# Queries projected with the head dimension on the partitions, their square sums taken during the projection

## What was changed

The 32 heads are projected with the weights as the stationary operand and 512 tokens as the moving one, so that a head's 128 elements lie on the partitions; only unit 0, which starts before all tokens are normalised, is projected as before and turned during unit 1 (`turn_first`). `q_rows` keeps heads x 128 x tokens, and an iteration loads its queries already turned. ScalarE squares each head's result in the projection, VectorE sums it over partitions in 32-row blocks (a block transpose and a reduction, `sum_head`), and four matmuls with a 0/1 matrix finish the sums (`sum_columns`), which go to DRAM and come back by iteration (`load_sums`). `turn_q`, `square_q` and `sum_q` are gone from the iterations.

```diff
 (SyncE)
-            def store_queries(n, col_of, half, g):
-                for t in range(NT):
-                    sp.wait_ge(acc_free, col_of + t + 1)
-                    for h2 in range(2):
-                        ...
-                        sp.dma_start(dst, src).then_inc(q_stored, 16)
+            def store_queries(n):
+                for h in range(4):
+                    sp.wait_ge(acc_free, 4 * n + h + 1)
+                    sp.dma_start(q_cols[4 * n + h], qst[h]).then_inc(q_stored, 16)
...
+            def load_sums(i):
+                sp.dma_start(ssq, sums_parts[:, i, :]).then_inc(q_summed, 16)
...
             def load_q(b, half):
-                sp.dma_start(qN, q_rows[half, :, b].rearrange("h s g j d -> h s (g j d)")).then_inc(qn_loaded, 16)
+                sp.dma_start(qN.rearrange("p (h s) -> p h s", h=16), q_parts[half][b]).then_inc(qn_loaded, 16)
...
-                    sp.wait_ge(hi_done, 8 * i + 11)
+                    sp.wait_ge(q_lo, 2 * i + 2)
                     load_q(*new)
+                    sp.wait_ge(q_var, i + 1)
+                    load_sums(i + 1)
 (TensorE)
+            def turn_first(t):
+                pe.wait_ge(acc_free, t + 1)
+                for h in range(4):
+                    tr = pe.transpose(first_banks[t][:, h * P:(h + 1) * P], first_rows[:, t, h * P:(h + 1) * P], ident[:])
+                tr.then_inc(q0_turned, 1)
+            def query_columns(n, par, chunks=False):
+                if not chunks:
+                    pe.wait_ge(w_lo, NC * n + NC)
+                for h in range(4):
+                    pe.wait_ge(acc_free, 4 * n - 3 + h)
+                    for q in range(3 * NC):
+                        c, p = divmod(q, 3)
+                        ...
+                        mm = pe.matmul(acc[h], wt[:, par, int(p == 1), c, h * P:(h + 1) * P],
+                                       act[:, 0, int(p == 2), c * UW:(c + 1) * UW], start=(q == 0), stop=(q == 3 * NC - 1))
+                        if chunks and h in (1, 2) and q in (7, 15):
+                            turn_first(2 * (h - 1) + q // 15)
+                    mm.then_inc(acc_done, 1)
+            def sum_columns():
+                pe.wait_ge(acc_free, 32)
+                pe.wait_ge(q_part, 32)
+                ...
+                for h in range(2):
+                    for e in range(2):
+                        r = 64 * h + 32 * e
+                        mm = pe.matmul(sum_rows[r:r + 32, :]..., sel, y[:, :, :, h, :, e]..., start=True, stop=True)
+                mm.then_inc(q_sums, 1)
...
-            def turn_q(i, half, m, par):
-                if half == 0:
-                    pe.wait_ge(qn_loaded, 16 * (i + 1))
-                turn(m, par, [qN[:, (4 * half + j) * P:(4 * half + j + 1) * P] for j in range(4)])
...
             def iteration(i, m, carry=True):
...
                 pe.wait_ge(lo_done, m if carry else m + 1)
+                pe.wait_ge(q_lo, 2 * i - 1)
...
                 scores(a, 0)
...
+                pe.wait_ge(q_lo, 2 * i)
                 scores(a, 2)
-                project(i, vacc[0], 0, 1, 0, 6)
-                turn_q(i, 0, m + 3, 0)
-                project(i, vacc[0], 0, 1, 6, 12)
+                project(i, vacc[0], 0, 1, 0, 12)
...
-                project(i, vacc[1], 1, 1, 12, 18)
-                turn_q(i, 1, m + 7, 0)
-                project(i, vacc[1], 1, 1, 18, 24).then_inc(v_done, 1)
+                project(i, vacc[1], 1, 1, 12, 24).then_inc(v_done, 1)
 (ScalarE)
+            def square(k, h, y):
+                if some(k - 1):
+                    sc.wait_ge(q_turned, k - 1)
+                sc.activation(sq[h % 2], y, ACT.Square).then_inc(q_squared, 1)
...
                 for t in range(NT):
                     sc.wait_ge(acc_done, 4 * n + t + 1)
+                    square(t if second else 4 * n + t, t, acc[t])
                     sc.activation(qst[t], acc[t], ACT.Copy).then_inc(acc_free, 1)
...
-            def square_q(i):
-                sc.wait_ge(qn_loaded, 16 * (i + 1))
-                ...
-                sc.activation(sqq, qN, ACT.Square).then_inc(q_squared, 1)
...
-            def hi_q(m, par, half):
-                hi(m, par, qT[0][:, half * 512:(half + 1) * 512], False)
+            def hi_q(i, half):
+                part_ = slice(half * 512, (half + 1) * 512)
+                sc.wait_ge(qn_loaded, 16 * (i + 1))
+                if some(i):
+                    sc.wait_ge(s_done, 4 * i - 2 + 2 * half)
+                sc.activation(qT[0][:, part_], qN[:, part_], ACT.Copy).then_inc(q_hi, 1)
 (VectorE)
+            def sum_head(k):
+                h = (k + 4) % 8 if k < 8 else k
+                v.wait_ge(q_squared, k + 1)
+                if k:
+                    v.wait_ge(q_part, k)
+                v.transpose(sqt, sq[k % 2]).then_inc(q_turned, 1)
+                v.wait_ge(q_turned, k + 1)
+                v.tensor_reduce(part[:, 16 * h:16 * h + 16], sqt.rearrange("p (a c) -> p a c", c=32), AX, ALU.add
+                                ).then_inc(q_part, 1)
...
-            def sum_q(i):
-                ...
-                v.tensor_reduce(ssq, sqq.rearrange("p (g d) -> p g d", g=8), AX, ALU.add).then_inc(q_summed, 1)
...
-            def lo_q(m, par, half):
-                hi_, dst = (qT[p][:, half * 512:(half + 1) * 512] for p in range(2))
-                lo(m, par, dst, hi_, False)
+            def lo_q(i, half):
+                part_ = slice(half * 512, (half + 1) * 512)
+                v.wait_ge(q_hi, 2 * i + half + 1)
+                v.tensor_tensor(qT[1][:, part_], qN[:, part_], qT[0][:, part_].bitcast(F32), ALU.subtract).then_inc(q_lo, 1)
```

More of the change, by code:

```diff
@@ L48 @@
 M_IT0 = 2 * NT
-M_TAIL = 8 * 16 + 3
+M_TAIL = 6 * 16 + 3
 M_LN2 = M_TAIL + 5
@@ L89, in perceiver @@
         sqk = G[:, 1024:1536]
-        sqq = G[:, 1536:2560]
+        sq = [G[:, 1536 + 512 * k:2048 + 512 * k] for k in range(2)]
+        sqt = G[:, 2560:3072]
+        part = G[:, 6144:6656]
+        sums = G[:, 3840:3968]
+        sel = G[:, 3968:4000]
+        first_rows = spare[:, 0:2048].rearrange("p (t n) -> p t n", t=NT)
+        first_cols = spare[:, 2048:4096].rearrange("p (h t n) -> p h t n", h=4, t=NT)
         sT = G[:, 2560:3072]
@@ L160, in perceiver @@
         oacc = ps[:, 5, 0:256]
+        sum_rows = ps[:, 5, 256:384]
+        first_banks = [ps[:, k, :] for k in (0, 1, 6, 7)]
         x_loaded = [sem(f"x_loaded{t}") for t in range(NT)]
@@ L177, in perceiver @@
         acc_done, acc_free = sem("acc_done"), sem("acc_free")
-        q_stored = sem("q_stored")
+        q_stored, q0_turned, q0_copied = sem("q_stored"), sem("q0_turned"), sem("q0_copied")
+        q_turned, q_part, q_sums, q_sums_read, sums_stored = (sem(n) for n in (
+            "q_turned", "q_part", "q_sums", "q_sums_read", "sums_stored"))
+        q_hi, q_lo, sel_ready = sem("q_hi"), sem("q_lo"), sem("sel_ready")
         k_done, k_squared, k_var, k_rstd, k_normed = (sem(n) for n in (
@@ L292, in by_column @@
             return rows.rearrange("p (a c i) -> p a c i", a=4, c=NC)
+        q_cols = q_rows.rearrange("a h b s g j d -> (a h b s g j d)").rearrange("(h d t) -> h d t", d=DH, t=B * S)
+        q_parts = q_cols.rearrange("(a h) d (b s) -> a b d h s", a=2, b=B)
+        sums_rows = ot_lo.rearrange("p a h b s -> p (a h b s)")[:, 0:P]
+        sums_parts = sums_rows.rearrange("p (i k) -> p i k", k=8)
         block = es.enter_context(nc.Block())
@@ L321, in _, with store_first @@
             sp.dma_start(gts[:, 0:1], gate.partition_broadcast(P)).then_inc(const_loaded, 16)
-            def store_queries(n, col_of, half, g):
-                for t in range(NT):
-                    sp.wait_ge(acc_free, col_of + t + 1)
-                    for h2 in range(2):
-                        src = qst[t].rearrange("p (j h d) -> p j h d", j=2, h=2)[:, :, h2, :]
-                        dst = q_rows[half, h2, 2 * t:2 * t + 2].rearrange("b s g j d -> (b s) g j d")[:, g]
-                        sp.dma_start(dst, src).then_inc(q_stored, 16)
+            def store_queries(n):
+                for h in range(4):
+                    sp.wait_ge(acc_free, 4 * n + h + 1)
+                    sp.dma_start(q_cols[4 * n + h], qst[h]).then_inc(q_stored, 16)
+            def store_first():
+                sp.wait_ge(q0_copied, NT)
+                for h in range(4):
+                    sp.dma_start(q_cols[h], first_cols[:, h].rearrange("p t n -> p (t n)")).then_inc(q_stored, 16)
+            def load_sums(i):
+                sp.dma_start(ssq, sums_parts[:, i, :]).then_inc(q_summed, 16)
             def load_ctx(b):
@@ L347, in _ @@
                     load_ctx(0)
-                store_queries(n, 4 * n, n // 4, n % 4)
+                if n:
+                    store_queries(n)
+                if n == 1:
+                    store_first()
                 if n == 5:
-                    sp.wait_ge(q_stored, 4 * NT * 32)
+                    sp.wait_ge(q_stored, 64 * 5)
```

(198 more changed lines are left out.)

6 lines of the change are left out of this document (removed).

## The computation

```python
def rmsnorm(x, w, eps=EPS):
    var = jnp.mean(xf * xf, axis=-1, keepdims=True)
    return w * (xf * jax.lax.rsqrt(var + eps)).astype(x.dtype)
q = (hidden_states @ q_proj_w.T).reshape(B, Q, 32, 128).transpose(0, 2, 1, 3)
k = (cross_attention_states @ k_proj_w.T).reshape(B, KV, 8, 128).transpose(0, 2, 1, 3)
v = ...
q = rmsnorm(q, q_norm_w)
k = rmsnorm(k, k_norm_w)          # k, v repeated 4 times over the heads
scores = jnp.einsum('bhqd,bhkd->bhqk', q, k) * scale + attention_mask
out = jnp.einsum('bhqk,bhkd->bhqd', softmax(scores), v)
out = out.transpose(0, 2, 1, 3).reshape(B, Q, 4096) @ o_proj_w.T
...
x = x + xattn(layernorm(x), ctx)      # then self-attention, then a mixing block with Sinkhorn steps
```

## The kernel as it stood

| | us |
|---|---|
| median of three runs | 1144.7 |
| the profiled execution's own time | 1145.13 |
| its span in the profile | 1143.3 |
| TensorE busy (matmuls) | 1074.3 (94%) |
| VectorE busy | 805.7 (70%) |
| ScalarE busy | 474.9 (42%) |
| GpSimd busy | 155.6 (14%) |
| share of TensorE in the chain that ended last | 82% |

### One profiled run, no edit

How to read it: one execution, slowest core, us unless ns; L and a number is a source line. 1 busy time by engine, 2 the same in 40 slices (tenths; PEclk the granted TensorE clock), 3 DMA queues, 4 the chain that set the end, 5 groups by cost and what they waited for, 6 DMA issues and landing times.

```text
span 1143.3 us, 17710 instructions
## 1 busy us (share of the span) xinstructions
PE 1074.3 (94%) x6412; PEld 902.8 (79%) x6412; DVE 805.7 (70%) x1837; ACT 474.9 (42%) x991; POOL 155.6 (14%) x162
## 2 busy tenths in 40 slices
PE   5999999999999998999999999999999999989636
PEld 3888888888888887888888878888888878877525
DVE  6754446576678868767668877666628799846998
ACT  4523324354544455545454454434214343422315
POOL 0000000333232232323323220000001000000000
PEclk9999999999999999999999999999999999999778
DMA  9876757234443323243444312699935413000001
GB/s 239 186 167 140 157 125 167 60 92 97 106 109 69 73 69 72 64 98 91 95 106 110 69 38 52 142 218 247 204 70 100 79 20 63 2 14 1 1 1 74
DMA packets 163947, 111.12 MB, mean 97 GB/s; under 512 B 73240, under 2 KB 155800, under 8 KB 163888
## 3 DMA queue, kind: packets, MB, share of 16 engines
q1 hardware_dynamic: 161632, 109.24, 43.7%
q10 hardware_dynamic: 2256, 1.11, 0.4%
HBM read 90.91 MB, written 18.87 MB: 96 GB/s over the span
## 4 chain that ended last, share of the span: by engine, by line
PE 82%; DVE 14%; ACT 2%; issue 1%; DMA 1%; ACTq 0%; POOL 0%; DVEq 0%
PE ps L480 28%; PE ps L537 28%; PE ps L875 8%; PE ps L466 5%; PE ps L548 4%; PE ps L565 3%; DVE wt L1411 2%; DVE small L1951 1%; DVE small L1955 1%; DVE small L1943 1%; DVE small L1947 1%; PE ps L654 1%; DVE small L1939 1%; DVE small L1935 1%; DMA raw<-in_L_xattn_q_proj_w 1%
## 5 line engine op out<-in xcount | busy, mean ns | idle before, releaser
L537 PE MATMUL ps<-wt,act 128*128 128x512 f32 x1536 | 389.2, 396 | 0.0
L480 PE MATMUL ps<-wt,act 128*128 128x512 f32 x1440 | 330.2, 391 | 4.5 <-DVE wt L1411 4.5
L480 PEld LDWEIGHTS ps<-wt,act 128*128 128x128 f32 x1440 | 271.3, 189 | 61.3 <-DVE act L1395 4.8
L537 PEld LDWEIGHTS ps<-wt,act 128*128 128x128 f32 x1536 | 275.9, 188 | 49.4
L1411 DVE TENSOR_TENSOR wt<-raw,wt 128x512 fp32r<-128x512 f32 x192 | 120.0, 684 | 85.7 <-ACT wt L992 85.7
L992 ACT ACTIVATE wt<-raw 128x512 fp32r<-128x512 f32 x192 | 106.5, 624 | 95.9 <-PE ps L480 52.5
L1395 DVE TENSOR_TENSOR act<-ps,act 128x512 fp32r<-128x512 f32 x112 | 75.9, 683 | 78.3 <-ACT act L987 78.3
L1403 DVE STREAM_TRANSPOSE raw<-raw 128x1024 f32<-128x1024 f32 x92 | 108.0, 1218 | 31.6 <-DMA raw<-in_L_xattn_o_proj_w 20.1
L875 PE MATMUL ps<-wt,act 128*128 128x512 f32 x480 | 122.8, 404 | 1.9 <-issue 1.2
L987 ACT ACTIVATE act<-ps 128x512 fp32r<-128x512 f32 x112 | 66.0, 597 | 114.0 <-PE ps L466 113.7
L2102 POOL TENSOR_TENSOR small<-small 128x4 f32<-128x4 f32 (+2 forms) x64 | 70.9, 1110 | 282.8 <-DVE small L1425 213.0
(11 more groups left out here) (149 smaller groups left out, 1086.0 us busy)
## 6 DMA issues: line engine op xcount, KB each, us to landing
xr<-in_ctx SPq DMA_DIRECT2D x64, 256.0 KB, 5.8
raw<-in_L_xattn_o_proj_w SPq DMA_DIRECT2D x32, 512.0 KB, 13.9
raw<-in_L_xattn_q_proj_w SPq DMA_DIRECT2D x28, 512.0 KB, 9.1
q_rows<-G SPq DMA_DIRECT2D x64, 128.0 KB, 3.5
xr<-q_rows SPq DMA_DIRECT2D x16, 512.0 KB
ot_hi<-spare SPq DMA_DIRECT2D x64, 128.0 KB, 3.0
act<-ot_hi SPq DMA_DIRECT2D x32, 256.0 KB, 9.1
raw<-in_L_xattn_k_proj_w SPq DMA_DIRECT2D x8, 512.0 KB, 9.7
```

What stands on the lines that cost most here:

```text
L480: mm = pe.matmul(banks[t], lhs(p == 2, c, t), wt[:, n_slot, int(p == 1), c, :], start=(acc_from and q == 0), stop=(acc_to and q == 3 * NC ...
L537: mm = pe.matmul(bank, src[int(p == 2)][:, c, kt * P:(kt + 1) * P], wt[:, slot, int(p == 1), c, :], start=(q == 0), stop=(q == 3 * NC - 1))
```

## On the chip

The edit saved 1.2% of the run time.

The changed kernel takes 1131.7 us (median of 4 runs, 1128.8 to 1133.6) against 1144.0 us before in the same comparison: a ratio of 0.9882, with a 95% interval of 0.9867 to 0.9896. It is faster by 12.4 us, and the interval allows 11.9 to 15.2 us. The forecast was 1128.5 us.

A forecast was written before the change was run, and what follows sets the result against it. The prediction took TensorE's queue as the limit: 19.0 us of turns leave, 2.4 us of turns and 0.6 us of sum products enter, net 16.0 us off 1144.7 us. It expected 1128.5 us, between 1123 and 1136.

The forecast's parts named there:

- the direction: Whole kernel: chances of 0.89 for faster, 0.06 for the same and 0.05 for slower.
- The bound: Projections and batch loop: TensorE is the limit, so time moves by what leaves or enters its queue.
- the price of a turn: Loop: 128 query transposes leave TensorE's queue at 148 ns each, 19.0 us in all.
- relief and lost fillers: Loop: VectorE and ScalarE each lose about 1 us per iteration, paying for the fillers that TensorE's gaps lose.
- What was added: TensorE's queue gains 16 turns of the first unit's queries, 2.4 us, and short products for the sums, 0.6 us.
- VectorE's 32 square sums: Query projection: some 1.3 us each, four in a unit of 22 us; VectorE comes to 15 to 16 us, which fits.
- The rival: Loop: query load in 256-byte pieces late by 3 us in 15 iterations, about 1174 us; held unlikely, slower 0.05.
- The sum: Whole kernel: net gain of 19.0 - 2.4 - 0.6 = 16.0 us.

The follow-up runs named there:

- the other three traces with the new projection: Changed kernel with idle turns put back (1145.8 us), with squares and sums put back (1135.1 us), and run again without edit (1131.8 us).
- a second comparison: The changed kernel run once more without any edit, beside the kernel before: 1131.8 us, ratio 0.9885 (0.9864 to 0.9907).

## Afterwards

### Why the forecast of the direction was right and its gain too large

**What made the kernel faster.** The time came out 12.4 us lower (1144.0 to 1131.7 us), and the main cause is the 128 query turns that left TensorE's queue: with these turns alone put back, on constant data and with nothing waiting for them, the loop took 496.4 us in place of 483.7 us, and the kernel 1145.8 us, as much as before. These 12.7 us are about three quarters of the 16.3 us that the loop saved. The other quarter is the relief of ScalarE and VectorE: with only their square and sum of the queries put back, the loop took 487.8 us, 4.1 us more. In the eleven of the 16 iterations that nothing else disturbs, the turns put back alone bring back the whole difference (30.35 to 31.28 us) and the squares and sums nothing of it.

**The bound.** That TensorE sets the time in the projections and in the loop held: it is busy for all 40 us from 120 to 160 us and all 100 us from 500 to 600 us, before and after, and its idle time in the whole loop is 5.0 us before and 3.4 us after.

**The step that failed: the price of a turn.** The forecast took a turn at 148 ns, the busy time of the row (19.0 us) over its 128 turns, and so 19.0 us in all. The turns cost 116 ns each where TensorE's queue is full (an iteration of 31.28 us became 30.35 us without eight of them), and 99 ns each over the loop (12.7 us over 128). A row's busy time overlaps with that of its neighbours: the rows of TensorE's products in the loop before add up to 572.9 us, in a loop of 500.0 us, and put back alone, the turns showed the same 19.0 us row and cost 12.7. The row of weight loads of the same turns, 15.8 us (123 ns each), would have been nearer. The Trainium skill's page "Perfetto Trace Analysis", in the section "Identifying the Most-Contended Engine", calls the busy share of matmuls a poor measure of how close a kernel is to its roofline, the most that the engine could do, and would have the weight loads' busy share read instead. This case agrees that the weight loads are the nearer reading, with 15.8 us and 19.0 us against the 14.9 us that 16 full iterations would give; but the page's reason is that pipelined instructions look smaller in a trace, and here the row of the turns was larger than what they cost.

**The step that was half right: relief and lost fillers.** The forecast let the lighter ScalarE and VectorE pay for the fillers that the gaps lose, with no gain left over. The turns had indeed filled waits, 14.9 - 12.7 = 2.2 us of them. But the relief was worth 4.1 us: with square and sum put back, TensorE's weight loads waited 9.7 us for VectorE, and 5.3 us without, for the most part at the scaling of the probabilities. How much of it is ScalarE's square and how much VectorE's sum was not tried. The net 1.9 us went missing from the sum, on the favourable side.

**What was added.** The turning of the first unit's queries was put at 2.4 us; the stage up to the loop grew by 2.0 us. In the other three traces with the new projection this stage ended 0.2 to 0.9 us sooner, because its first product started sooner; from its 85th product on it took 157.0 us in all four, and 155.0 us before. The products of the sums were put at 0.6 us, their row; they cost about 0.8 us (the loop's first iteration, 23.69 us before, took 24.48 us with them and the turns). VectorE's 32 square sums, at 1.39 us each, cost no time that can be seen: TensorE stays busy through the projection while VectorE goes from 18.6 to 26.6 us of 40. That they fit held.

**The rival.** The forecast's strongest way to a slower kernel, 1174 us by a query load that comes late, did not come about: the load in 256-byte pieces lands in 4.2 us, and no wait of the loop is for it.

**The sum.** With the measured terms it is 12.7 + 4.1 - 0.8 - 2.0 = 14.0 us, where the forecast had 16.0. That the two lie so near is in part luck: the turns were taken 4.1 us too dear (19.0 for 14.9 us), and the relief that was left out gave 1.9 us of that back. The traces show 14.4 and 14.5 us up to the second attention. The medians show 12.4 and, in a second comparison, 13.1 us, and both intervals hold 14.4 (the first ends at 15.2 us).

What remains between them is the last stage, which the change does not touch and which took 262.2 us before and 261.1 to 265.0 us in four traces with the same number of products. In the two traces of the changed kernel, its longest and its shortest, the 3.9 us arise around falls of TensorE's granted clock to 0.50 of full speed, the 1.2 GHz level: in one stretch of the longer trace, where the clock fell shortly after a wait of 2.49 us, 82 products took 2.8 us longer than in the other, where it stayed at full speed after a wait of 0.91 us. The Trainium skill's page "TensorE: Matmul & The Clock Gate", in the section "HAM oscillation — how this bites in real kernels", tells of such falls after waits for transfers between groups of products; here the wait was shorter than in its example, and for VectorE. Whether the clock makes all the scatter of the last stage is not shown, as no run holds it.

### What to carry to other kernels

Price what leaves a full TensorE queue by the distance between two equal places of the queue with and without it, not by the busy time of its row, which overlaps with its neighbours (148 ns a turn by the row, 116 ns by the distance). Ask also what the removed instructions had filled, and which wait the other engines' removed work had fed: here the first took 2.2 us back and the second gave 4.1 us. Work moved to a stage in which its engine has room, as VectorE's sums in the projection, can be free even at 43 us of busy time. And look at single iterations as well as at the sum: where nothing else disturbs them, they show the price of one part alone.

### What the runs showed of the hardware

A load of 512 KB in pieces of 256 bytes landed 4.2 us (median) after its issue, and stores of 128 KB in such pieces after 3.0 us before the change and 2.0 us after it (medians): small pieces were not dear here, where the DMA engines were busy for 0.4 of the loop's time. Products with weights and activations exchanged as operands kept their pace: 178 of them started in the 40 us from 100 to 140 us, before as after. The same stage with the same number of instructions took 261.1 to 265.0 us in five traces, so a difference of 2 or 3 us between two single traces needs a look at where it arises before the change is held to account for it.
